# Low weight parts, powers and TensorE order in a scan block, and a feed-forward written out step by step

**Profile.** The page is one execution under the profiler, slowest core; times in us unless marked ns, Lnnn a source line. Parts: engine busy times, 40 slices in busy tenths (PEclk is TensorE's granted clock), DMA queues, the critical chain, the costliest instruction groups (busy, mean ns, idle before and its releaser), DMA issues. The chain is left out here.

```text
span 4790.7 us, 73741 instructions
## 1 busy us (share of the span) xinstructions
PE 3970.2 (83%) x26062; PEld 3406.0 (71%) x26062; DVE 2577.6 (54%) x5536; ACT 1475.4 (31%) x4473; POOL 1259.3 (26%) x1748
## 2 busy tenths in 40 slices
PE   7999999982746999998589999977776859998685
PEld 5888888872625898887288888866654548887354
DVE  6777777755563545454645555565164344444732
ACT  3444444433342222222422222233312234443022
POOL 1111111101322333333033333322205710000075
PEclk9999999995878999999799999988888979999898
DMA  1000000001001000000010000010047820000497
GB/s 57 9 10 9 10 10 9 6 1 53 1 14 42 31 31 31 31 31 17 15 55 31 31 23 23 31 42 9 0 128 187 207 86 1 1 1 32 124 249 176
DMA packets 148533, 221.78 MB, mean 46 GB/s; under 512 B 25978, under 2 KB 102458, under 8 KB 147531
## 3 DMA queue, kind: packets, MB, share of 16 engines
q1 hardware_dynamic: 123434, 177.86, 11.5%
q0 software_dynamic: 24864, 40.91, 4.6%
HBM read 182.22 MB, written 36.50 MB: 46 GB/s over the span
## 5 line engine op out<-in xcount | busy, mean ns | idle before, releaser
L1566 PE MATMUL ssm_pBC<-ssm_x_inner_high,ssm_w_bc_high 128*128 128x256 f32 x2304 | 705.4, 306 | 38.7 <-POOL ssm_w_bc_low L1512 38.7
L1566 PE MATMUL ssm_pBC<-ssm_x_inner_low,ssm_w_bc_high 128*128 128x256 f32 x2304 | 645.4, 280 | 0.0
L1566 PE MATMUL ssm_pBC<-ssm_x_inner_high,ssm_w_bc_low 128*128 128x256 f32 x2304 | 645.3, 280 | 0.0
L1566 PEld LDWEIGHTS ssm_pBC<-ssm_x_inner_high,ssm_w_bc_high 128*128 128x128 f32 x2304 | 435.7, 189 | 52.6 <-issue 38.9
L1566 PEld LDWEIGHTS ssm_pBC<-ssm_x_inner_low,ssm_w_bc_high 128*128 128x128 f32 x2304 | 436.5, 189 | 2.4
L1566 PEld LDWEIGHTS ssm_pBC<-ssm_x_inner_high,ssm_w_bc_low 128*128 128x128 f32 x2304 | 434.3, 189 | 0.0
L1520 POOL TENSOR_TENSOR ssm_inv<-ssm_ssq_bounded,ssm_minus_half 128x8 f32<-128x8 f32 x96 | 158.2, 1648 | 760.6 <-DVE ssm_ssq_bounded L1737 760.4
L839 POOL TENSOR_TENSOR attn_a_oss_eps<-attn_a_oss,attn_a_eps_o 128x4 f32<-128x4 f32 x64 | 12.9, 201 | 876.6 <-ACT attn_a_sqo L750 876.6
L1700 ACT ACTIVATE ssm_zth<-ssm_zt 128x256 f32<-128x256 f32 x96 | 40.0, 417 | 649.7 <-DVE ssm_zt L1774 649.7
L1512 POOL TENSOR_TENSOR ssm_w_bc_low<-ssm_w_bc,ssm_w_bc_high 128x1024 fp32r<-128x1024 f32 x78 | 186.3, 2391 | 187.7 <-ACT ssm_w_bc_high L1683 187.7
L2336 POOL DMA_INDIRECT x_rows<-moe_exp_out,moe_token_of_slot x128 | 203.2, 1587 | 71.3 <-issue 35.6
(11 more groups left out here) (518 smaller groups left out, 11748.3 us busy)
## 6 DMA issues: line engine op xcount, KB each, us to landing
moe_w<-in_w13T SPq DMA_DIRECT2D x128, 352.0 KB, 4.2
ssm_w_bc<-in_xw_bc SPq DMA_DIRECT2D x78, 512.0 KB, 4.8
moe_w<-in_w2T SPq DMA_DIRECT2D x128, 192.0 KB, 5.0
attn_a_w_stage<-in_w_qkvg SPq DMA_DIRECT2D x56, 128.0 KB, 2.2
xn_rows<-moe_first_xn SPq DMA_DIRECT2D x2, 2560.0 KB, 9.6
x_rows<-moe_route_zero_rows SPq DMA_DIRECT2D x2, 2176.0 KB, 8.8
x_rows<-all_x SPq DMA_DIRECT2D x2, 2048.0 KB, 8.8
all_x<-x_rows SPq DMA_DIRECT2D x8, 512.0 KB, 7.0
```

Of the source, the lines that this page charges most:

```text
L1566: last = mm(pBC[q][:, h, :], ws[w_part][:, k, h, :], xm[x_part][:, k, ds((m % HB) * SEQ, SEQ)], start=(k + h + w_part + x_part == 0), stop ...
```

**Old kernel.**

| what | us |
|---|---|
| median of 3 runs | 4792.81 (4790.42 to 4797.32) |
| the profiled execution, its own time | 4792.43 |
| its span in the profile | 4790.7 (mean granted clock 0.926) |
| TensorE busy in the span | 3970.2 (83%) |
| VectorE, ScalarE, GpSimd busy | 2577.6, 1475.4, 1259.3 |
| first feed-forward, 1179 to 1346, with the norm behind it | 167, TensorE busy 115.87, clock 0.85 |
| second feed-forward, 3203 to 3346 | 143, TensorE busy 109.79, clock 0.88 |
| scan, stretch 2000 to 2200 | 200, TensorE busy 185.60, VectorE 102.06, GpSimd 75.57, clock 1.00 |

**Reference program.**

```python
x = x + _L0_attn_a_ref(_layernorm(x), ...)
x = x + _L0_ffn_ref(_layernorm(x), w_gate_up, w_proj)
x = x + _L0_attn_b_ref(_layernorm(x), ...)
x = x + _L0_ffn_ref(_layernorm(x), w_gate_up, w_proj)
...
def _L0_ffn_ref(x, w_gate_up, w_proj):          # H = 1024
    gate, up = jnp.split(x @ ternary_quant(w_gate_up).T, 2, axis=-1)
    h = silu(gate) * up
    return rms_norm(h) @ ternary_quant(w_proj).T

def _L0_attn_b_ref(...):                        # 24 heads, S = Dh = 64, Di = 1536
    ...                                         # x, z: projection, convolution, silu
    xp = (x @ x_proj_w.T + x_proj_b).reshape(Bsz, L, H, 1 + 2 * S)
    dt, Bs, Cs = xp[..., 0], xp[..., 1:1 + S], xp[..., 1 + S:]
    Bs, Cs = Bs / max(norm(Bs), 1e-12), Cs / max(norm(Cs), 1e-12)
    # for each token t:
    #   pe = mean(((1 - a_t) * B_t * mean(x_t)) ** 2)
    #   alpha = clip(base + (1 - base) * relu(tanh(beta * pe / (ema + 1e-6))), 0.01, 0.999)
    #   h = alpha * h + (1 - alpha) * B_t x_t ;  y = C_t h
    return hidden_states + res_gate * ((Y * silu(z)) @ out_proj_w.T + out_proj_b)
```

**Change tried.** Scan: the low weight parts are made on VectorE (group 0 after the gate of z, group 1 after yz, group 2 in the next round after x is added). On GpSimd x_mc comes first, and the power of B's squares and that of C's are two instructions, with the alphas' inputs between them. TensorE runs the squares and products after three chunks (before: after two), and a chunk stands between the two heads' outputs. VectorE adds the bias of z ahead of the decay.

```diff
-            def split_low(pair, k):                       # on GpSimd, at the end of the round, k = 0, 1, 2
-                pool.wait_ge(w_high[k], pair + 1)
-                G.tensor_tensor(group(ws[1], k), group(wx, k), group(ws[0], k), ALU.subtract).then_inc(w_low[k], 1)
             def round_(...):                              # GpSimd
+                if front:
+                    wait(pool, xt_out, m)
+                    carry(nc, g, carrier, m)
+                    G.tensor_tensor(xmc[:], ..., ALU.add).then_inc(xm_copied, 1)
                 if back:
                     pool.wait_ge(ss_kept, n + 1)
                     wait(pool, yz_ready, n)
-                    G.tensor_tensor(inv (8 columns), q8, small8[:], ALU.pow).then_inc(inv_ready, 1)
+                    G.tensor_tensor(inv[:, 0] (4 columns), q8[:, 0], small8[:, 0:4], ALU.pow).then_inc(inv_ready, 1)
                     ...                                   # three products: q1
-                if front:
-                    ...                                   # xmc, as above
-                if back:
+                    G.tensor_tensor(inv[:, 1] (4 columns), q8[:, 1], small8[:, 0:4], ALU.pow).then_inc(invc_ready, 1)
                     ...                                   # ab_now
-                if split:
-                    for k in range(KG):
-                        split_low(m // HB + 1, k)
@@ TensorE, one round
-                part(range(0, 1))
+                part(range(0, 2))
                 if tail:
                     turn_y()
-                part(range(1, 2))
+                part(range(2, 3))
                 if back:
                     squares(); products(0); products(1)
-                part(range(2, 3))
                 if tail:
                     project_out()
                 part(range(3, 6))
                 ...                                       # project_z, spread_alpha
                 part(range(6, 10))
                 if back:
-                    outputs()
-                part(range(10, 12))
+                    outputs(0)
+                part(range(10, 11))
+                if back:
+                    outputs(1)
+                part(range(11, 12))
@@ VectorE, one round
                 ...                                       # ssq, q8; x added
+                if fresh:                                 # first round of a pair of heads
+                    split_low(m // HB, 2)
                 ...                                       # alpha, wj
+                if front:
+                    ...                                   # zt = pZ + bias (before: after the decay)
                 ...                                       # decay and ad of both heads; gz
+                if split:                                 # last round of a pair of heads
+                    split_low(m // HB + 1, 0)
                 if back:
                     dve.wait_ge(y_out, n + 1)
+                    dve.wait_ge(invc_ready, n + 1)
                     ...                                   # yz
+                if split:
+                    split_low(m // HB + 1, 1)
```

```diff
@@ TensorE
-                    for j in range(CH):                   # in each round
-                        gate_up(j)
-                        if back and j == 2:
-                            sum_squares()
-                        if back and 2 <= j < 2 + NU:
-                            project(j - 2)                # 16 matmuls
+                for i in range(STEPS + CH + LATE):        # 32 + 8 + 2
+                    if i < STEPS:
+                        gate_up(i)                        # gate waits for silu i - 3, up for h i - 2
+                    b = i - CH - LATE
+                    if b >= 0:
+                        project(b)                        # half of 128 tokens: 8 matmuls
+                        if b % CH == 0:
+                            sum_squares(b // CH)
@@ GpSimd
-                            nc.gpsimd.tensor_tensor(acc[q][:], ..., sq[j % 2][:], ALU.add).then_inc(summed, 1)
@@ VectorE, step i
+                    silu(i)
+                    low(i - 1)
+                    h(i)
+                    add_square(i - 1)                     # acc += sq, on VectorE
+                    if b >= 0 and b % CH == 0:
+                        ...                               # ssum
+                    if b >= 0 and b % 2 == 1:
+                        ...                               # x += y * inv
```

More of the change, by code:

```diff
@@ L975, in ternary_ffn_block @@
     rounds = TOKENS // NT
+    STEPS = rounds * CH
+    LATE = 2
     two = range(2)
@@ L980, in ternary_ffn_block, with halves_before, sums_to @@
         hl = [s.sb(f"h_low{i}", [P, CH, NT], F32R) for i in two]
[L981 removed]
+        th, sg = ([s.sb(f"{n}{i}", [P, NT]) for i in two] for n in ("tanh", "silu"))
+        h, sq = ([s.sb(f"{n}{i}", [P, NT]) for i in range(3)] for n in ("h", "h_square"))
         acc = [s.sb(f"square_sum{i}", [P, NT]) for i in two]
[L983 to L984 removed]
+        ssum, inv = ([s.sb(f"{n}{i}", [P, NU]) for i in two] for n in ("ssum", "inv"))
+        gate = [s.ps(f"gate{i}", [P, NT]) for i in range(3)]
+        up = [s.ps(f"up{i}", [P, NT]) for i in two]
         y = [s.ps(f"y{i}", [P, D]) for i in two]
         ss = s.ps("ss", [P, NU])
[L987 to L991, removed]
+        (x_high, x_low, gate_out, up_out, tanh_ready, silu_ready, h_ready, high_ready, squared, low_ready, summed, ss_out,
+         ssum_ready, inv_ready, y_half, y_added) = (s.sem(n) for n in (
+             "x_high_ready", "x_low_ready", "gate_out", "up_out", "tanh_ready", "silu_ready", "h_ready", "high_ready", "squared",
+             "low_ready", "summed", "ss_out", "ssum_ready", "inv_ready", "y_half", "y_added"))
+        def halves_before(n):
+            return 2 * NU * n
+        def sums_to(b):
+            return b // CH * (CH - 1) + b % CH
         with nc.Block() as block:
@@ L997, in _, with gate_up @@
                 mm = nc.tensor.matmul
+                def gate_up(i):
+                    m, j = i // CH, i % CH
+                    if j == 0:
+                        pe.wait_ge(x_low, m + 1)
+                    wait(pe, silu_ready, i - 2)
+                    for k in range(KD):
+                        for part in (xh, xl):
+                            last = mm(gate[i % 3][:], guT[:, k, j * P:(j + 1) * P], part[:, k, m * NT:(m + 1) * NT],
+                                      start=(k == 0 and part is xh), stop=(k == KD - 1 and part is xl))
+                    last.then_inc(gate_out, 1)
+                    wait(pe, h_ready, i - 1)
+                    for k in range(KD):
+                        for part in (xh, xl):
+                            last = mm(up[i % 2][:], guT[:, k, H_FF + j * P:H_FF + (j + 1) * P], part[:, k, m * NT:(m + 1) * NT],
+                                      start=(k == 0 and part is xh), stop=(k == KD - 1 and part is xl))
+                    last.then_inc(up_out, 1)
@@ new lines, in sum_squares, with project @@
+                def sum_squares(n):
+                    pe.wait_ge(summed, (n + 1) * (CH - 1))
+                    wait(pe, ssum_ready, n)
+                    for u in range(NU):
+                        last = mm(ss[:, u:u + 1], acc[n % 2][:, u * P:(u + 1) * P], g.ones[:, 0:1], start=True, stop=True)
+                    last.then_inc(ss_out, 1)
+                def project(i):
+                    n, u, half = i // CH, (i % CH) // 2, i % 2
+                    if i % CH == 0:
+                        pe.wait_ge(low_ready, (n + 1) * CH)
+                    if half == 0:
+                        wait(pe, y_added, n * NU + u - 1)
+                    for j in range(half * CH // 2, (half + 1) * CH // 2):
+                        for part in (hh[n % 2], hl[n % 2]):
+                            last = mm(y[u % 2][:], part[:, j, u * P:(u + 1) * P], wpT[:, j, :],
+                                      start=(j == 0 and part is hh[n % 2]), stop=(j == CH - 1 and part is hl[n % 2]))
+                    last.then_inc(y_half, 1)
@@ L998, in _ @@
                 if reloaded is not None:
                     pe.wait_ge(reloaded, 32)
[L1001 to L1024, removed]
-                        for j in range(CH):
[L1026 to L1031, removed]
-                        if front:
-                            gate_up(j)
-                        if back and j == 2:
-                            sum_squares()
-                        if back and 2 <= j < 2 + NU:
-                            project(j - 2)
@@ L1046, in round_ @@
[L1046 to L1062, removed]
@@ L1064, in _ @@
-                pipelined(act, rounds, round_)
+                    F(xh[:, :, c * NT:(c + 1) * NT], g.xT[:, :, c * NT:(c + 1) * NT], ACT.Copy).then_inc(x_high, 1)
+                for i in range(STEPS + 1):
+                    if i < STEPS:
+                        act.wait_ge(gate_out, i + 1)
+                        wait(act, silu_ready, i - 1)
```

(137 more changed lines are left out.)

15 lines of the change are left out of this document (3 added, 12 removed).

**Outcome.** Faster: a run takes 4.3% less time than it did.

The changed kernel took 4583.85 us (median of 4 runs, 4582.44 to 4592.54), the kernel before 4793.88 us beside it (4 runs). The ratio is 0.9566, 95% interval 0.9552 to 0.9579: 210 us less, where 135 us less was forecast (145 by the sum, less 10 held back).

A forecast was written before the change was run, and what follows sets the result against it. The prediction took TensorE to set the scan's pace, losing time to waits; 95 us from the scan plus 50 us from two feed-forwards gave 145 us, less 10 us held back: 4658 us, range 4622 to 4712 us.

The forecast's parts named there:

- 10 held back: Whole kernel: 10 us kept off the 145 us sum for a late VectorE low part, or one that delays yz.
- 95 and 50 us: Predicted gains: 95 us less in the scan, 50 us less in the two feed-forward blocks.
- alpha is late because of the low weight parts on GpSimd: Scan: a 2.36 us low part delays the power to 1810.76 from about 1808.9; VectorE's bound beside it takes 1.92 us.
- 70 of the 77.7 us of waiting for alpha would go: Scan: TensorE's wait for the spread of alpha, 77.7 us in 50 of 96 rounds, would lose 70 us.
- 15 us for the wait of TensorE's squares for the turned x: Scan: 15 of the 21.1 us that TensorE's squares wait for the turned x would go.
- 10 us for the split outputs and a faster start of both halves: Scan: about 10 us less from splitting the outputs and starting both halves faster.
- the halved power and the early x_mc shorten alpha's path: Scan, GpSimd: x_mc goes ahead of the power, and the power alpha waits for, 1.65 us before, is halved.
- 25 us less in each feed-forward: Feed-forward: each of two 143 us blocks would take 114 to 118 us; 25 us less booked each, 50 in all.
- 93 us for 32 steps of 2.9 us, 15 us of tail and 6 us of start: Feed-forward block: VectorE's four operations of about 0.69 us and half an x addition set the step; 114 to 118 us.
- VectorE would gain by no longer meeting GpSimd's sums: Feed-forward: each low part takes 1.11 us on VectorE beside GpSimd's sums, against 0.69 us for the like h.
- The way to the other side: Late low parts delay scan rounds and feed-forward steps take 4.6 us: both gains lost, about 4815 us; chance of slower 0.03.

**Why the forecast had the direction and missed the size.**

The main cause of the 210 us: TensorE sets the pace of both stages, and the change takes away waits in front of it. A group of four rounds of the scan went from 63.7 to 58.1 us, and a feed-forward from 137 or 138 to 98 us. The two scans gave 133 us by the traces and the two feed-forwards 78 us; with the old feed-forward put back alone the kernel took 4660.1 us, so the two add up. The forecast had 95 and 50 us, less 10 us held back.

**That alpha is late because of the low weight parts on GpSimd, held.** With these parts alone back on GpSimd the kernel took 4667.9 us, 84 us more than the 4583.9 of the changed one, the largest of the four single parts of the scan's change. TensorE's wait for alpha was 77.7 us before, 26.2 after, and 93.8 with the parts put back. The traces show two mechanisms. On GpSimd a part of 2.36 us stands ahead of the power that alpha needs: it started at 1808.21 and the power at 1810.76, 0.19 us after its end. And a small VectorE instruction that starts beside such a part ends only when the part ends: the bound of alpha took 2.28 us in place of 0.17, the bound of the squares 1.92. How the 84 us divide between the two was not measured. The Trainium skill states in "SBUF — State Buffer", section "Who interferes with whom", that VectorE and GpSimd have one pair of ports in common, and that when a VectorE instruction in a two-port mode, which tensor_scalar can enter, meets GpSimd, whoever issues first has the pair for its whole instruction. By that rule, the trace agrees: the bound of alpha, a tensor_scalar, started 0.09 us after GpSimd's part and ended 0.03 us after it.

**That 70 of the 77.7 us of waiting for alpha would go, was too much: 51.5 went.** The first round of each pair of heads still waits. There the third low part runs on VectorE from 1740.73 to 1741.95, and GpSimd's second power, which started at 1740.72, takes 2.09 us in place of 1.00; alpha's inputs are copied behind it. So the instruction that is slowed beside the other engine's can be GpSimd's too. With the squares one chunk earlier, so that alpha has a chunk more to come in, this wait fell to 3.2 us.

**The main step that failed: 15 us for the wait of TensorE's squares for the turned x, and 10 us for the split outputs and a faster start of both halves.** The forecast took these from the waits of TensorE's matmul rows, where the squares wait 21.1 us and the outputs 4.2 us. But a round without new weights, which has no wait for alpha, went from 15.03 to 14.25 us. That is 0.78 us, or 75 us over 96 rounds, against the 25 booked. The rows of the weight loads had most of it: waits of 37.9 us for the squares and 29.5 us for the outputs before, 3.0 and 5.1 after. The faster start did not come: TensorE waited 38.7 us for the first low part at the two starts before, and 38.1 after.

Why the matmul rows hid it: the end of a matmul is modelled in the trace and reaches past its successor's start (0.28 us long, 0.12 us from start to start in this loop), so a short gap behind it is partly counted as busy. Three groups of four rounds show this, from 1808.48 to 1999.55 before and from 1738.23 to 1912.75 after, with the same 1442 matmuls recorded and the granted clock 1.00 in both. They became 16.6 us shorter; the matmul rows' idle time fell by 10.1 us, from 13.1 to 3.0, and that of the weight loads by 14.4, from 21.3 to 6.9. The Trainium skill says in "Perfetto Trace Analysis", section "Identifying the Most-Contended Engine", that TensorE's headroom is to be judged by MFU (the matmuls' arithmetic as a share of the peak) and the weight loads' busy share, not by the matmuls' busy share. The trace agrees for the weight loads: the gain was more than all the idle time that the matmul rows had.

What each is worth by itself was measured. With the two heads' outputs together again the kernel took 4622.5 us, 39 more (0.39 us a round); with the squares one chunk earlier it took 4605.2 us, 21 more (0.44 us in three of four rounds, given back in the fourth, where alpha was late). These two make up the 0.78 us of a round. The bias of z ahead of the decay was not put back alone.

**That the halved power and the early x_mc shorten alpha's path, held for the two together; the trace gives it to x_mc.** With one power and x_mc behind it again the kernel took 4620.9 us, 37 more, and TensorE waited for alpha in 93 rounds, 51.4 us in all. But the forecast took the power that alpha waits for to be half as long. In the changed kernel the second half, 1.00 us, still stands ahead of the copy of alpha's inputs, and the two halves take 2.02 us against 1.65 for the whole. The way from the start of the power to that copy went from 3.39 to 2.87 us because x_mc, 0.74 us, left it. ScalarE's value, the other thing that alpha needs, was ready at 1770.43 in one such round, 0.89 us before VectorE went on at 1771.32, behind the copy. What the halving is worth by itself, and whether the second half would do better behind the copy, was not run.

The squares' later place takes a chunk of cover from alpha, so it needs the shorter path. The four parts of the scan put back one at a time sum to 84 + 39 + 37 + 21 = 181 us, more than the 133 us of all: they overlap, and each part put back alone meets the others' new order.

**The second step that failed: 25 us less in each feed-forward; it was 39 to 40.** The forecast had 93 us for 32 steps of 2.9 us, 15 us of tail and 6 us of start, 114 us for a stretch of 143, and booked 118. Measured were 84.4 us from the first gate to the last, which is 2.72 us a step, 14 us from there to the last addition and 3 us ahead of the first gate, within a stretch of 103 us. The steps were the largest term that was mis-sized. VectorE's four operations of 0.68 us start 0.60 us apart, so the first ten steps, without a down projection, took 2.40 us each for the most part; the others took 2.79 us, with TensorE busy 64.74 us of 65.

The forecast also left the clock out. Before, TensorE was idle for 33.2 of 143 us, and its granted clock was 0.88; after, it was idle for 6.5 of 103 us and the clock 0.98, 1.00 in the steady part. 1.00 is the level of 2.4 GHz; 0.88 is a mixture of the two levels. The same 544 matmuls were busy 109.8 us before and 96.5 after, so by these rows the matmuls of before alone are longer than the whole stretch of after. Of the 40 us, 26.7 are idle time by these rows and 13.3 busy time; some of the 13.3 can be gaps that the rows count as busy, as in the scan. No run held the clock while it changed the waits, so how much the clock gave is read from the trace and not shown by an experiment.

**That VectorE would gain by no longer meeting GpSimd's sums, was right for one instruction and not the cause.** The low part did go from 1.11 to 0.68 us. But with the sums back on GpSimd in the written-out order the kernel took 4574.1 us, no more than the changed kernel, and the low part stayed at 0.69 us: written out, it is mostly done when the addition starts. The adding on VectorE costs about 2.4 us a block by the traces. The half projection behind each gate and up, the third buffers and the split semaphores were not tried apart, so which of them carries the feed-forward's gain is open.

The way to the other side was low parts that come late at the first chunk of a pair or stand ahead of alpha, and a feed-forward step of 4.6 us. It did not come: the step took 2.72 us, and but for the start of each half, the B and C projection has no wait for a low part in the trace of after. Only the part beside the second power cost something, 26 us of waiting left.

**What to carry to other kernels.**

Where TensorE sets the pace, read its waits from the weight-load rows, and check them against the length of a round between two like instructions; here the matmul rows showed 25 us of waits for squares and outputs where the weight loads' rows showed 67. Look for small instructions that take the time of a neighbour on the other of VectorE and GpSimd: an instruction with a short path behind it should not stand beside a long one there, on either side. When an instruction is split to bring its first half early, look where the second half lands: here it stood ahead of the next thing that the path needs. When waits go in a stage whose granted clock was below full, put a term for the clock into the sum: here the same matmuls were busy 109.8 us at 0.88 and 96.5 at 0.98.

**What was not expected of the hardware.**

- A GpSimd power over 4 columns took 1.00 to 1.02 us and over 8 columns 1.65 us in the same place, so by an estimate from these two each column takes 0.16 us, and about 0.4 us is fixed.
- GpSimd is also the one that waits: its power of 1.00 us took 2.09 us beside a VectorE subtraction of 1.22 us that started 0.01 us later by the trace.
- In the written-out feed-forward a VectorE product with one input in PSUM kept its 0.68 us beside a GpSimd addition of 1.36 us (1216.22 and 1216.10 in the timeline with the sums on GpSimd), where before the change a low part with both inputs in SBUF took 1.60 us beside an addition of 1.29 us that had started 0.24 us earlier.
